# Start-up of a two-layer graph network kernel: loads, set-up work and issue orders rearranged

## The diff under test

It does five things. (1) SyncE's queue starts with the first node rows and the two index copies; the paddings are written as one line each from one partition. The sorted check no longer has loads of its own: it reads the index rows `raw`, and GpSimd issues two of its gather pairs before it instead of one. (2) The attributes of chunks 0 to 2 are read straight from the input; the copy of all attributes into `ea_rows` is issued on ScalarE's queue after the first square. (3) Weights for the edge stage go over SyncE's queue, those of layer 1 later still; their centring, the bias rows and the lookup tables are done on VectorE at the first `l_steps`. (4) Index columns are made after node step 0's pieces. (5) The five steps without node work, and the order within each step on each engine, are new.

```diff
-    WITHOUT = (3, 11, 15, 33, 39)
+    WITHOUT = (9, 15, 24, 30, 33)
...
@@ SyncE
-            sp.dma_start(early_raw[0:EARLY, :], src[...]); sp.dma_start(early_raw[EARLY:, :], dst[...])
-            ... four loads of pair_a, pair_b
-            ... dst_line, src_line copies; wait pads_ready
-            sp.dma_start(dst_line[E + 1:EP + 2].rearrange("(n a) -> n a", a=1), zpad[0:NP_ + 1, 1:2]).then_inc(lines_in, 16)
-            sp.dma_start(src_line[E:EP].rearrange("(n a) -> n a", a=1), zpad[0:NP_, 0:1]).then_inc(lines_in, 16)
-            sp.dma_start(ea_rows[E:EP, :], padding[0:NP_, 0:EF].bitcast(F32)).then_inc(lines_in, 16)
-            dense(load_x, 1)
-            sp.wait_ge(lines_in, 16 * 6)
-            sp.wait_ge(ordered, ORDERED)
+            dense(load_x, 0)
+            ... dst_line, src_line copies; wait pads_ready
+                sp.dma_start(one_line(dst_line[E + 1:EP + 2]), zpad[0:1, 1, 0:NP_ + 1]).then_inc(lines_in, 16)
+                sp.dma_start(one_line(src_line[E:EP]), zpad[0:1, 0, 0:NP_]).then_inc(lines_in, 16)
+                sp.dma_start(ea_rows[E:EP, :], padding[0:NP_, 0:EF].bitcast(F32)).then_inc(attrs_in, 16)
+            dense(load_x, 1)
+            sp.wait_ge(lines_in, 16 * 5)
             ... raw[:, 0..3] loads
+            edge(load_ea, 2)                  # chunks 0 to 2 from edge_attr itself
+            ... w_m1, w_m1e, w_m2, w_u1n loads (from ScalarE's queue)
             sp.wait_ge(index_step, I_ROWS)
             ... same_line, src1_line stores
+            ... bd_s1, then load_same/load_src of chunks 0, 1, then cen (late_w_in)
@@ GpSimd
-            x_rows(0, er_in[0])
+            for t in range(FIRST):            # FIRST = 2
+                x_rows(t, er_in[0])
             pool.wait_ge(falls_step, L_FLAG)
@@ TensorE
-            pe.wait_ge(index_step, I_ROWS)
-            ... six transposes of the index rows
-            pe.wait_ge(dense_step, D_READY)
 
             begin(0)
-            edge_weights()
+            index_columns()                   # the six transposes
             for m in range(1, M1):
                 begin(m)
+            edge_weights()                    # no longer waits for the bias rows
@@ ScalarE
-            act.dma_start(ea_rows[0:E, :]..., edge_attr...).then_inc(attrs_in, 16)   # in the set-up
+            A(eps_root[:, :], eps_c[:, :], ACT.Sqrt)
+                if s == 0:                    # in f_sq1_
+                    act.dma_start(rows(ea_rows[0:E, :]), rows(edge_attr)).then_inc(attrs_in, 16)
@@ VectorE
-            after(V.tensor_tensor(falls[:, :], pair_a[:, :], pair_b[:, :], ALU.is_gt))
+            dve.wait_ge(raw_in, 16 * 4)
+            after(V.tensor_tensor(falls[:, :], rd(2), rd(1), ALU.is_gt))
+            after(V.scalar_tensor_tensor(falls[:, :], rd(1), 0.0, falls[:, :], ALU.is_ge, ALU.mult))
             def l_steps(c):
+                if c == 0:
+                    late_weights()            # centring of layer 1, bias rows
+                    lookup_tables()
-            edge_weights()
-            for m in range(M1):
-                begin(m)
-            lookup_tables()
+            begin(0)
+            index_columns()
+            for m in range(1, M1):
+                begin(m)
+            edge_weights()
@@ orders within a step, for instance VectorE's stage 2
             def stage2(m):
                 c = K2 * (m - M2)
+                dense(g_var_, node_step(m - 3))
+                dense(f_sum, node_step(m - 1))
+                edge(q_scan, c)
+                edge(q_mean_, c)
+                edge(q_scan, c + 1)
                 dense(g_rec, node_step(m - 3))
-                dense(g_scale, node_step(m - 3))
-                dense(f_sum, node_step(m - 1))
-                edge(q_scan, c + 1)
-                edge(q_mean_, c + 1)
                 dense(f_var2_, node_step(m - 1))
+                edge(q_mean_, c + 1)
...
@@ and SyncE's stage 2
                 edge(load_x1, c + 3)
-                edge(load_ql, c + 2)
-                edge(store_h1, c - 2)
+                dense(load_x, node_step(m + 2))
+                edge(load_x1, c + 4)
+                edge(load_ql, c + 4)
+                edge(store_h1, c)
                 dense(store_o, node_step(m - 3))
```

More of the change, by code:

```diff
@@ L92, in build_gnn @@
     EARLY = 8
+    FIRST = 2
     FINE = NCH - 5
@@ L325, in through, with edge_rows, attrs @@
             return sum(each[j // NCH] for j in range(k % ring, k + 1, ring))
+        def edge_rows(dram, c, base):
+            return dram[base + c * EC:base + (c + 1) * EC, :].rearrange("(t p) f -> p t f", p=P)
+        def attrs(c):
+            return ea[:, c % 3, 0:TC * EF].rearrange("p (t f) -> p t f", f=EF)
+        raw_lines = [line.rearrange("(a q p) -> q a p", a=2, p=P)
+                     for line in (src_line[0:EP], dst_line[1:EP + 1], dst_line[0:EP], dst_line[2:EP + 2])]
         def gathered(k):
@@ L340, in _, with lines_of @@
             ab = dict(b=100)
[L341 to L350, removed]
[L351 to L355 removed]
+            NP_ = EP - E
+            def lines_of():
+                sp.dma_start(dst_line[1:E + 1].rearrange("(b n) -> b n", **ab), dst.rearrange("(b n) -> b n", **ab)).then_inc(lines_in, 16)
+                sp.dma_start(src_line[0:E].rearrange("(b n) -> b n", **ab), src.rearrange("(b n) -> b n", **ab)).then_inc(lines_in, 16)
+                sp.wait_ge(pads_ready, 3)
+                sp.dma_start(one_line(dst_line[0:1]), zpad[0:1, 1, 0:1]).then_inc(lines_in, 16)
+                sp.dma_start(one_line(dst_line[E + 1:EP + 2]), zpad[0:1, 1, 0:NP_ + 1]).then_inc(lines_in, 16)
+                sp.dma_start(one_line(src_line[E:EP]), zpad[0:1, 0, 0:NP_]).then_inc(lines_in, 16)
+                sp.dma_start(ea_rows[E:EP, :], padding[0:NP_, 0:EF].bitcast(F32)).then_inc(attrs_in, 16)
             dense, edge = in_turn(ND), in_turn(NCH)
@@ L382, in load_ea @@
                 wait(sp, m_T_ps, count(c - 3))
-                sp.dma_start(ea[:, c % 3, 0:TC * EF].rearrange("p (t f) -> p t f", f=EF), edge_rows(ea_rows, c, 0)).then_inc(ea_in[c % 3], 16)
+                if c == 3:
+                    sp.wait_ge(attrs_in, 32)
+                sp.dma_start(attrs(c), edge_rows(edge_attr if c < 3 else ea_rows, c, 0)).then_inc(ea_in[c % 3], 16)
             def load_same(c):
@@ L451, in load_tl @@
                 load_lines(t_k(c), c, line_in[t_k(c) % 3])
+            dense(load_x, 0)
+            lines_of()
             dense(load_x, 1)
-            sp.wait_ge(lines_in, 16 * 6)
-            sp.wait_ge(ordered, ORDERED)
-            line = lambda ap: ap.rearrange("(a q p) -> q a p", a=2, p=P)
-            for n, s in enumerate((src_line[0:EP], dst_line[1:EP + 1], dst_line[0:EP], dst_line[2:EP + 2])):
-                sp.dma_start(raw[:, n], line(s)).then_inc(raw_in, 16)
-            sp.wait_ge(index_step, I_ROWS)
@@ L460, in _ @@
-            sp.dma_start(line(same_line), rowf[:, 3]).then_inc(same_out, 16)
-            sp.dma_start(line(src1_line), rowf[:, 4]).then_inc(same_out, 16)
+            sp.wait_ge(lines_in, 16 * 5)
+            for n, line in enumerate(raw_lines):
+                sp.dma_start(raw[:, n], line).then_inc(raw_in, 16)
+            sp.wait_ge(zeroed, 2)
+            edge(load_ea, 2)
+            sp.dma_start(w_m1[0:H, 0:H], W_m1[H:2 * H, :]).then_inc(edge_w_in, 16)
+            sp.dma_start(w_m1[H:P, 0:H], W_m1[0:H, :]).then_inc(edge_w_in, 16)
@@ new lines, in _ @@
+            for t in range(TC):
+                sp.dma_start(w_m1e[EF * t:EF * (t + 1), t, 0:H], W_m1[2 * H:2 * H + EF, :]).then_inc(edge_w_in, 16)
+            sp.dma_start(w_m2[0:H, :], W_m2).then_inc(edge_w_in, 16)
+            sp.dma_start(w_m2[H:H + 1, :], one_line(b_m2)).then_inc(edge_w_in, 16)
+            sp.dma_start(w_u1n[:, :], W_u1[H:2 * H, :]).then_inc(edge_w_in, 16)
+            sp.wait_ge(index_step, I_ROWS)
+            lanes = lambda ap: ap.rearrange("(a q p) -> q a p", a=2, p=P)
@@ new lines, in _ @@
+            sp.dma_start(lanes(same_line), rowf[:, 3]).then_inc(same_out, 16)
+            sp.dma_start(lanes(src1_line), rowf[:, 4]).then_inc(same_out, 16)
+            dense(load_x, 2)
+            for lo in (0, H):
+                sp.dma_start(bd_s1[lo:lo + H, lo:lo + H], W_self1).then_inc(late_w_in, 16)
+            sp.wait_ge(same_out, 32)
+            for c in range(2):
+                edge(load_same, c)
+                edge(load_src, c)
+            sp.dma_start(cen[:, CB2], b_2.partition_broadcast(P)).then_inc(late_w_in, 16)
@@ L463, in _ @@
+            for lo in (0, H):
+                sp.dma_start(cen[lo:lo + H, CS2], W_self2).then_inc(late_w_in, 16)
+            sp.dma_start(cen[0:H, CL2], W_neigh2).then_inc(late_w_in, 16)
+            sp.dma_start(cen[H:P, CL2], W_self2).then_inc(late_w_in, 16)
             blocks = lambda at, n: dst_line[at:at + n * LR].rearrange("(q j) -> q j", j=LR)
-            sp.wait_ge(zeroed, 2)
             for n, (own, before) in enumerate(((l_dst, l_dstb), (l_next, l_nextb))):
```

(153 more changed lines are left out.)

139 lines of the change are left out of this document (42 added, 97 removed).

## The program it belongs to

```python
# layer 0
msg = relu(concat[x[dst], x[src], edge_attr] @ W_m1 + b_m1) @ W_m2 + b_m2
agg = segment_sum(msg, dst, N)
upd = relu(concat[x, agg] @ W_u1 + b_u1) @ W_u2 + b_u2
x   = layernorm(x + layernorm(x + upd) * gamma + beta)
# layer 1
conv = lambda h, Ws, Wn, b: h @ Ws + (segment_sum(h[src], dst, N) * inv_deg) @ Wn + b
h    = relu(conv(x, W_self1, W_neigh1, b1))
x    = layernorm(x + conv(h, W_self2, W_neigh2, b2))
```

## The kernel as it stood

| | |
|---|---|
| time, median of 3 | 1397.04 us |
| the profiled execution, its own time | 1399.07 us |
| its span | 1396.6 us |
| granted TensorE clock, mean | 0.978 |
| PE busy | 1295.8 us (93%) |
| VectorE (DVE) busy | 1080.3 us (77%) |
| GpSimd (POOL) busy | 978.2 us (70%) |
| ScalarE (ACT) busy | 891.3 us (64%) |

### Profiler output for the unedited kernel

One profiled execution on the slowest core, in us unless ns is written; L12 is line 12 of the kernel. 1 busy time (PEld: TensorE's weight loads), 2 busy tenths in 40 slices (PEclk: granted clock), 3 DMA queues, 4 the chain that ended last, 5 costly groups with the idle time before them and its releaser, 6 DMA issues.

```text
span 1396.6 us, 27337 instructions
## 1 busy us (share of the span) xinstructions
PE 1295.8 (93%) x9228; PEld 1085.3 (78%) x9228; DVE 1080.3 (77%) x2107; ACT 891.3 (64%) x1815; POOL 978.2 (70%) x990
## 2 busy tenths in 40 slices
PE   0599999999999999789999999999999999999990
PEld 0477787777778777589898988888888888888870
DVE  2467777777777877577888777899999988888880
ACT  0356666666666666556665666777777777777760
POOL 4667777777777773466667771777777777777775
PEclk9899999999999999999999999999999999999995
DMA  6334445444443554277777785677777743333320
GB/s 112 80 70 113 108 96 116 113 109 109 115 108 89 121 122 85 66 196 189 191 182 196 180 208 131 156 182 168 181 185 169 171 118 93 96 98 98 99 84 33
DMA packets 298402, 179.36 MB, mean 128 GB/s; under 512 B 234088, under 2 KB 237514, under 8 KB 298212
## 3 DMA queue, kind: packets, MB, share of 16 engines
q1 hardware_dynamic: 265366, 144.78, 41.3%
q0 software_dynamic: 31360, 30.94, 10.7%
q10 hardware_dynamic: 1538, 1.90, 0.4%
HBM read 120.52 MB, written 60.01 MB: 129 GB/s over the span
## 4 chain that ended last, share of the span: by engine, by line
PE 90%; DVE 3%; DMA 2%; ACT 1%; issue 1%; POOL 1%; SPq 1%; ACTq 0%; DVEq 0%
PE psF L732 15%; PE psM L732 11%; PE psE L732 10%; PE psM L725 6%; PE psG L732 5%; PE psF L725 5%; PE psG L770 5%; PE psF L746 5%; PE psM L791 3%; PE psM L801 3%; PE psM L793 3%; PE psM L800 3%; PE psE L820 3%; PE psG L725 2%; PE psE L864 1%; PE psM L864 1%
## 5 line engine op out<-in xcount | busy, mean ns | idle before, releaser
L610 POOL DMA_INDIRECT er<-in_x,edges x376 | 376.2, 1001 | 136.0 <-issue 113.1
L610 POOL DMA_INDIRECT er<-x_rows,rows x196 | 185.2, 945 | 114.6 <-issue 53.0
L610 POOL DMA_INDIRECT er<-h_rows,rows x196 | 196.1, 1001 | 87.6 <-issue 59.4
L684 POOL DMA_INDIRECT out_rows<-held,edges x196 | 204.2, 1042 | 59.7 <-issue 59.7
L1420 DVE TENSOR_TENSOR_SCAN psM<-same,psM 64x512 f32<-64x512 f32 x98 | 125.2, 1278 | 11.5 <-DMA inv<-inv_line 4.8
L732 PE MATMUL psM<-bd_c,held 128*128 128x128 f32 x784 | 126.0, 277 | 0.5 <-DVE held L1374 0.5
L732 PE MATMUL psF<-bd_u,f_U 128*128 128x128 f32 x632 | 124.4, 279 | 0.8 <-ACT f_U L1010 0.8
L732 PE MATMUL psF<-bd_c,f_xT 128*128 128x128 f32 x632 | 124.2, 279 | 0.0
L1362 DVE TENSOR_REDUCE n_var<-held 128x8 f32<-128x512 f32 x98 | 66.8, 682 | 64.0 <-ACT held L1014 63.9
L732 PEld LDWEIGHTS psM<-bd_c,held 128*128 128x128 f32 x784 | 108.1, 193 | 8.7 <-DVE held L1374 4.4
L1018 ACT ACTIVATE f_std<-f_var,eps_c 128x8 f32<-128x8 f32 x196 | 58.0, 296 | 77.6 <-DVE f_var L1362 77.3
(11 more groups left out here) (228 smaller groups left out, 3580.7 us busy)
## 6 DMA issues: line engine op xcount, KB each, us to landing
xd<-in_x SPq DMA_DIRECT2D x98, 256.0 KB, 3.9
out_rows<-g_out SPq DMA_DIRECT2D x98, 256.0 KB, 2.0
held<-src_line SPq DMA_DIRECT2D x49, 256.0 KB, 4.1
x_rows<-held SPq DMA_DIRECT2D x98, 128.0 KB
same<-same_line SPq DMA_DIRECT2D x98, 128.0 KB
inv<-inv_line SPq DMA_DIRECT2D x98, 128.0 KB
h_rows<-late SPq DMA_DIRECT2D x98, 128.0 KB
same<-same_line SPq DMA_DIRECT2D x49, 130.0 KB
```

The source lines that it names most:

```text
L610: pool.indirect_dma_start(into, None, table, bass.IndirectOffsetOnAxis(index, 0)).then_inc(s, 16)
L684: pool.indirect_dma_start(out, bass.IndirectOffsetOnAxis(edges[:, SIDX, t:t + 1], 0), held[:, t * H:(t + 1) * H], None, bounds_check=bound ...
```

## Measured

Faster: a run takes 2.2% less time than it did.

The kernel after takes 1367.07 us (median of 4 runs, 1366.35 to 1367.17), beside 1397.06 us before: 30.0 us less, a ratio of 0.9782 with a 95% interval of 0.9770 to 0.9794. The profiled execution's span is 1365.5 us, 31.1 less than before; TensorE is busy 1299.3 us (95%), much as before, so the time went out of its idle stretches.

What follows compares the result with a forecast made beforehand. TensorE was taken to bound the kernel from about 75 to 1350 us, GpSimd's scatters the tail. Loads 14 less, check 2 more, columns 2 less, set-up 6 less: about 20 us, giving 1377 us, range 1363 to 1389.

Steps and rivals of the forecast that it cites:

- The paddings and the index loads: Start-up, ahead of the first node step: TensorE's two waits shrink from 23.3 to about 9 us, 14 less.
- The order check behind these loads: Start-up: the order check now stands behind the index loads and adds 2 us.
- the index columns' work leaving the front: Front of the first node step: the columns' transposes (1.24 us) and round trip over VectorE leave it, 2 us less.
- Bias rows and lookup tables put off: First steps: bias rows and lookup tables leave them, ending TensorE waits of 3.0 and 4.1 us, 6 us less.
- A node step moved from stage 2 to stage 1: Stages 1 and 2: one node step changes stage, work of the same size, so nothing gained or lost.
- the new orders: Inside the steps: the new orders were put at 0, give or take 6 us.
- Stage 1 is full on both engines.: Stage 1: GpSimd gathers four tiles' rows later but without its 8 us wait, no tighter than TensorE; both are full.
- The scatters only shift with TensorE.: Tail: GpSimd's scatters run back to back, one each 1.29 us, beginning after stage 3's last gather, so shift with TensorE.
- Stalls from the new orders, the strongest way to the other side.: Some 70 steps: TensorE stalls 0.35 us in each, 25 us against 20, ending at 1402 us; chance of slower 0.08.

## Afterwards

### Why the prediction was right in its direction and too small in its size

The forecast was 1377 us (1363 to 1389), 20 us less than before; the kernel takes 1367.07 us, 30.0 us less. The main cause is the one it named: the first node step on TensorE starts at 12.9 us instead of 34.6, since the index loads that it waits for are no longer held up, and a TensorE that is nearly full from 75 us to the end of stage 3, but for the crossing to stage 2, carries most of the lead to the end. With the start-up part of the change alone, and the old orders, the kernel gained 23.9 us. The points one by one:

- *The paddings and the index loads, forecast 14 us less.* Right in mechanism, too small: their waits went from 11.40 and 11.88 us to 2.22 and 3.39, 17.7 us less. Both causes were named and both are shown by undoing them one at a time. Writing the 88 and 89 padding numbers one by one again cost 9.0 us; issuing the 1.6 MB attribute copy in the set-up again cost 6.6 us, because the index loads then took 9.28 us instead of 3.39. Changed in the old kernel and nothing else, the paddings alone gave 11.5 us. What the start-up gained beyond the 9.0 and the 6.6 us was not taken apart further; the comparison loads that it drops were not tried alone.
- *The order check behind these loads, forecast to cost 2 us, and the index columns' work leaving the front, forecast to bring 2.* In size about so: the check's three VectorE steps and its transpose stand between the loads' end at 10.8 us and the node step at 12.9; the columns' transposes and the VectorE work ahead of them took from 31.5 to 34.6 us before. With the 17.7 us above, and the last padding issued 2.8 us earlier, they make up the 21.8 us by which the first node step moved.
- *Bias rows and lookup tables put off, forecast 6 us, the sum of two waits on TensorE, 3.0 and 4.1 us.* The step failed for the tables: with that work back on VectorE ahead of stage 1, TensorE waited 4.2 us there again, and yet the kernel took 1367.21 us, the same. The wait was real but not worth its length. Put off, the work stands behind the first chunk's scan; with the piece behind it, it fills VectorE from 43.0 to 53.7 us, and the chunk's next reduction starts no earlier for it (53.69 us, and 53.84 with the work put back). The other wait, 3.0 us for the bias rows ahead of the second node step, stayed away in that run too, so no run gives its price.
- *Between the first node step and the first edge chunk, forecast only that wait.* Here the lead grew from 21.7 to 26.3 us. Two things of the old chain are gone: the 3.0 us wait for the bias rows, and two table loads of ScalarE, 1.28 us each, of which the forecast says nothing. The kernel after has one, at 4.98 us, ahead of all ScalarE work that TensorE needs. Neither was tried alone, so how the 4.6 us divide stays open. The table loads of the kernel before, two lines, and of the kernel after:

```profile
35.58 1.28 ACT L1002 ACT_TABLE_LOAD   x1 [35.58 <-PE psF L725]
49.95 1.28 ACT L1018 ACT_TABLE_LOAD   x1
4.98 1.28 ACT L1005 ACT_TABLE_LOAD   x1 [4.98 <-issue]
```

- *A node step moved from stage 2 to stage 1, forecast nothing, and the new orders, forecast nothing, give or take 6.* This step failed most: together they gave 9.8 us without the new start-up and 6.6 on top of it (1373.81 us with the start-up alone, 1367.21 us, in runs taken together, for the whole change with its late set-up work put back, which costs nothing). The two stages are not alike. With the early start and the old orders, TensorE waited 6.7 us for gathered rows in stage 1, while GpSimd had no wait on it between 100 and 560 us; from the first chunk to stage 2's first product TensorE was idle 25.4 us. With the moved step and the new orders it was idle 13.7 us there, so that the step found room, stage 2's products took 257.5 us instead of 264.7, and they began as early (581.1 against 580.7 us). The new orders also made gathering itself shorter in stage 1, 361.7 us of GpSimd's time instead of 376.0. How much is due to the step and how much to the orders stays open: a kernel with the list alone changed was not timed.
- *"Stage 1 is full on both engines."* Read rightly, but not followed through: if both are full, a start earlier by more on TensorE than on GpSimd makes gathering the limit. With the start-up alone a lead of 28.0 us at the first chunk had become 19.4 at the last. That GpSimd would be no tighter than TensorE there was wrong for that kernel.
- *The scatters only shift with TensorE.* A term that the forecast did not have: they also take less time, 258.5 us from the first to the last instead of 262.6. That accounts for 4.1 of the 31.1 us between the two spans. The forecast counted 1.29 us for each scatter; before, the mean was 1.35 (262.6 us over 195), since 31 of the 196 took longer than 1.1 us, and 20 do after.
- *Stalls from the new orders, the strongest way to the other side.* They did not come: stage 3's rows take 251.1 us instead of 251.7.

So the 20 us were 14 from the loads, 6 from set-up put off, and two small terms that cancelled; measured, it is 22 at the first node step, 5 more by the first edge chunk, nothing from putting off the tables, 7 to 10 from what was put at nothing, and 4 in the tail, with part of the early lead lost in stage 1 (8.6 us of it under the old orders). That the time still fell within the range is in part luck: a term that was worth nothing stood in for others that were left out.

### What to carry to other kernels

When a full engine starts late, follow its first wait back through the loads and look at each transfer's shape and company before its size: here two DMAs of some 90 single numbers cost 9.0 us and one large copy that nobody needed yet 6.6. A wait in a trace is not a price: 4.2 us of waiting on TensorE, put back whole, cost nothing. So name the piece that work put off will stand in front of, before counting a gain. And where two engines are both full in a stage, cost a moved piece by what limits the stage after the change, not by its own length.

### What the runs showed of the hardware

A padding's shape can cost more than its size: two of 356 and 352 bytes, written one number per partition, landed 10.97 us after issue with no attribute copy in flight, and 2.22 us after it as one line each. The 4-byte packets are not what took the time. In the 10 us from 5 to 15 us of the slow kernel the SyncE queue moved 382 packets with 0.22 MB at 74.5% of the sixteen DMA engines' time. By their records the 192 packets of 4 bytes took 0.01 us each, and the 102 packets of 2 KB, which are node rows, 1.12 us each on average, against 0.11 us in the kernel after. Of the 4-byte packets 183 start between 5 and 6 us; the 28 packets of 2 KB that start in the 2 us behind them took 2.0 us (24 of them) and 7.4 us (4) on average. So with the single numbers what comes behind them is held up; by what means, no trace here shows.

The Trainium skill, "DMA: Bandwidth & Descriptors", section "Why a DMA increments its semaphore by 16 and not by 1", says that a copy is spread over the largest number of engines up to 16 that divides the slowest dimension of both sides. By that the 88 numbers go to 11 engines and the 89, a prime, to one. No run here shows the split, and it does not account for the 10.97 us by itself: 89 packets of 0.01 us, one behind the other, would take 0.9 us, an estimate from the packet records.

A scatter from GpSimd takes longer when it starts while VectorE is at `g_out`, the last piece of a node step and the only TENSOR_TENSOR beside the scatters that takes both inputs from SBUF. Most of the 196 scatters take 0.98 us. In the kernel before 31 took over 1.1 us, mostly 1.37, and in the kernel after 20; each of these 51 started during a `g_out`, with more than 0.2 us of it to go, and ended 0.85 to 0.86 us after it. SyncE's store of the node step is issued 0.03 us behind `g_out` and so falls into all 51 as well, but it also falls into 21 short ones, 5 before and 16 after. Of these, 9 started before their `g_out`, 8 when it was over, 2 within 0.16 us of its end (1.01 and 1.02 us), and 2 only 0.03 us behind its start. Of the kernel before, a long scatter and a short one, each with its `g_out` and its store (start us, us, what):

```profile
1264.19 0.69 DVE L1370 TENSOR_TENSOR g_out<-g_r,g_rstd 128x512 f32<-128x512 f32 x1
1264.37 1.37 POOL L684 DMA_INDIRECT out_rows<-held,edges  x1 [0.30 <-issue]
1264.91 0.34 SPq L379 DMA_DIRECT2D out_rows<-g_out  x1
```

```profile
1140.82 0.98 POOL L684 DMA_INDIRECT out_rows<-held,edges  x1 [0.30 <-issue]
1140.89 0.68 DVE L1370 TENSOR_TENSOR g_out<-g_r,g_rstd 128x512 f32<-128x512 f32 x1
1141.60 0.34 SPq L379 DMA_DIRECT2D out_rows<-g_out  x1
```

Five scatters take 5 x 1.287 us, 6.43, and with one long one 6.82, the spacing of the long ones before, from 1155 us to 1346 us without a break; after, such trains break off several times (1178 to 1206 us, 1287 to 1315 us). The three kernels with the old start-up needed 262.2 to 262.6 us for the scatters, with 30 or 31 long ones, and the five with the new one 257.7 to 258.5 us, with 19 or 20, whatever the orders. Why the start-up decides how often the two meet stays open, and that `g_out` is the cause is read from these traces; no run moved it away from a scatter.
